# Prologue of a patch-attention kernel: batch 0 alone up to its first score, edge rows copied by ScalarE, first scores split by part

**Profile.** How to read it: one execution, slowest core, us unless ns; L and a number is a source line. 1 busy time by engine, 2 the same in 40 slices (tenths; PEclk the granted TensorE clock), 3 DMA queues, 4 the chain that set the end, 5 groups by cost and what they waited for, 6 DMA issues and landing times.

```text
span 428.3 us, 7232 instructions
## 1 busy us (share of the span) xinstructions
PE 376.6 (88%) x2467; PEld 268.8 (63%) x2467; DVE 328.6 (77%) x585; ACT 263.7 (62%) x601; POOL 238.5 (56%) x222
## 2 busy tenths in 40 slices
PE   1897997798989999977789988999999999999995
PEld 1685786698988798965447644545555555455442
DVE  5976447878888888878685668888888888888833
ACT  2455275488888788875163775655555655645572
POOL 4729422656566647553420046776686668667761
PEclk9999798599999999999996899999999999999999
DMA  4000720620100010100000000000000000000000
GB/s 137 0 2 0 98 62 0 91 69 5 45 25 26 11 41 5 45 2 0 0 2 0 0 2 1 7 2 5 5 6 1 7 6 2 5 5 6 2 5 11
DMA packets 3156, 7.95 MB, mean 19 GB/s; under 512 B 752, under 2 KB 1136, under 8 KB 2960
## 3 DMA queue, kind: packets, MB, share of 16 engines
q1 hardware_dynamic: 3120, 7.49, 8.0%
HBM read 1.47 MB, written 0.59 MB: 5 GB/s over the span
## 4 chain that ended last, share of the span: by engine, by line
PE 57%; DVE 21%; POOL 7%; ACT 7%; issue 6%; DMA 1%; SPq 0%; DVEq 0%; ACTq 0%; POOLq 0%
PE ps L709 11%; PE ps L652 10%; PE ps L692 6%; PE ps L589 5%; PE ps L551 4%; PE ps L576 4%; PE ps L440 3%; POOL rsum L402 3%; POOL prob L383 3%; DVE es L1205 3%; ACT yt L847 3%; DVE small L1184 3%; PE ps L563 2%; DVE small L1116 2%; PE ps L461 2%
## 5 line engine op out<-in xcount | busy, mean ns | idle before, releaser
L1184 DVE TENSOR_REDUCE small<-ps 128x1 f32<-128x512 f32 (+1 forms) x180 | 109.6, 633 | 31.0 <-PE ps L652 30.2
L932 ACT ACTIVATE ex<-ps 128x384 f32<-128x384 f32 x216 | 91.4, 494 | 56.6 <-PE ps L692 56.3
L421 POOL TENSOR_TENSOR es<-ex 128x384 f32<-128x384 f32 x58 | 60.4, 1041 | 78.4 <-PE ps L711 44.5
L652 PE MATMUL ps<-kst,qst 96*128 96x512 f32 (+1 forms) x180 | 74.5, 438 | 1.6 <-DVE small L1184 1.3
L402 POOL TENSOR_TENSOR rsum<-rsum,prob 128x576 f32<-128x576 f32 x36 | 48.8, 1356 | 36.5 <-DVE rsum L1138 36.5
L709 PE MATMUL ps<-ex,vst 128*32 128x384 f32 x432 | 60.9, 497 | 7.8 <-DVE es L1205 7.4
L424 POOL TENSOR_TENSOR es<-es,ex 128x384 f32<-128x384 f32 x58 | 60.3, 1039 | 4.5
L652 PEld LDWEIGHTS ps<-kst,qst 96*128 96x128 f32 x180 | 33.1, 194 | 43.8 <-DVE small L1184 29.7
L711 PE MATMUL ps<-es,wts 128*32 128x384 f32 x144 | 60.0, 498 | 0.0
L692 PE MATMUL ps<-qst,kst 98*128 98x384 f32 x216 | 50.8, 343 | 1.8 <-ACT qst L921 1.8
L383 POOL TENSOR_SCALAR prob<-prob,small 128x576 f32<-128x576 f32 x18 | 32.4, 1798 | 34.9 <-DVE small L1123 34.9
(11 more groups left out here) (147 smaller groups left out, 611.1 us busy)
## 6 DMA issues: line engine op xcount, KB each, us to landing
prob<-prob SPq DMA_DIRECT2D x12, 252.0 KB, 2.8
mrest<-mst SPq DMA_DIRECT2D x6, 144.0 KB, 5.8
wts<-in_w SPq DMA_DIRECT2D x1, 857.5 KB, 5.9
mst<-mst SPq DMA_DIRECT2D x4, 192.0 KB, 4.6
x<-in_x SPq DMA_DIRECT2D x2, 288.0 KB, 4.1
out<-res SPq DMA_DIRECT2D x12, 48.0 KB, 1.5
wh<-wl SPq DMA_DIRECT2D x4, 108.0 KB, 3.9
wrst<-wl SPq DMA_DIRECT2D x6, 36.0 KB, 2.1
```

What stands on the lines that cost most here:

```text
L421: own(nc.gpsimd.tensor_tensor(v, ex[:, k % EX], ex[:, (k + 1) % EX], ALU.add))
L652: mm(ps[:, k % 2, 0:MAXU[u][1]], qst[b][0:96, q0:q0 + P], kst[b][0:96, MAXU[u][0]:MAXU[u][0] + MAXU[u][1]], start=True, stop=True).then_in ...
L932: A(ex[:, k % EX], ps[:, 3 + k % 4, 0:CH], ACT.Exp).then_inc(S["s_exp"], 1)
L1184: V.reduce_max(mx[:, n % 2, t, u:u + 1], ps[:, k % 2, 0:MAXU[u][1]], AX.X).then_inc(S["a_max"], 1)
```

**Old kernel.**

| what | us |
|---|---|
| median of 3 runs | 432.15 (431.18 to 433.54) |
| profiled execution, its own time | 430.13 |
| its span | 428.3 |
| PE busy / DVE busy / ACT busy / POOL busy | 376.6 / 328.6 / 263.7 / 238.5 |

**Computes.**

```python
def _L0_conv_ref(x, W1, b1, a1, W2, b2, a2, Wa, ba, aa, Wd, bd):
    ...
    embed_w = prelu(conv1x1(x, Wa, ba), aa)
    match_in = prelu(conv1x1(x, W1, b1), a1)
    raw_w = extract_patches(embed_w, kernel, s)
    ref = x.reshape(B, C, H // s, s, W // s, s).mean(axis=(3, 5))
    ref = prelu(conv1x1(ref, W2, b2), a2)
    w = extract_patches(ref, k, 1)
    norm = jnp.maximum(jnp.sqrt(jnp.sum(w * w, axis=(2, 3, 4), keepdims=True)), EPS)
    wn = (w / norm).reshape(B, -1, C // 2 * k * k)
    xp = extract_patches(match_in, k, 1).reshape(B, -1, C // 2 * k * k)
    yi = jnp.einsum('blc,bqc->blq', wn, xp)
    yi = jax.nn.softmax(yi * SOFTMAX_SCALE, axis=1)
    ...
    yt = jax.vmap(tconv)(yi, raw_w)
    yd = lax.conv_general_dilated(yt, Wd, (2, 2), ((1, 1), (1, 1)), dimension_numbers=('NCHW', 'OIHW', 'NCHW'))
    ...
x = x + _L0_conv_ref(_gn(x), ...)
x = x + _L1_conv_ref(_gn(x), ...)
```

**Change tried.** The weights that the first products need come by a DMA of their own, issued by ScalarE, and are split first; the rest is split on GpSimd once batch 0's normalised map has its low part. Up to the first score, the engines work on batch 0, except for batch 1's reference map, which moves on TensorE and ScalarE to after the fourth match product. Batch 1's squares, norms and the fold of batch 0's embedding move into steps 0 and 1. The two copies of edge rows go from VectorE to ScalarE (for batch 1, to step 6). The first score waits for the high part of the patches only, and for the low part ahead of its fourth pair of products. GpSimd's work that is needed late (`negi`, `x1` plus bias) moves to step 2. Groups of filler products that TensorE runs while waiting are cut and placed anew.

```diff
+EARLY0, EARLY1 = COLS["b1"][0], COLS["w2", 0][0] + 96
...
-            sp.dma_start(wts[:], w_d).then_inc(S["w_in"], 16)
+            for c0, c1 in ((EARLY1, NWT), (0, EARLY0)):
+                sp.dma_start(wts[:, c0:c1], w_d[:, c0:c1]).then_inc(S["w_in"], 16)
-                sp.wait_ge(S["m_ready"], 3 * (b + 1))
+                sp.wait_ge(S["m_rows"], 2 * (b + 1))
...
+            pool.wait_ge(S["w_high"], 1)
+            e = slice(0, EARLY1 - SPLIT0)
+            nc.gpsimd.tensor_tensor(wsl[:, e], wts[:, SPLIT0:EARLY1], wsh[:, e].bitcast(F32), ALU.subtract).then_inc(S["w_low"], 1)
             pool.wait_ge(S["gn_ready"], 1)
-            pool.wait_ge(S["w_in"], 16)
             nc.gpsimd.tensor_tensor(rstd, veps, wt("mhalf", 0, B * C)[:, 0:1], ALU.pow).then_inc(S["rstd_ready"], 1)
-            pool.wait_ge(S["w_high"], 1)
-            nc.gpsimd.tensor_tensor(wsl[:], wts[:, SPLIT0:NWT], wsh[:].bitcast(F32), ALU.subtract).then_inc(S["w_low"], 1)
-            nc.gpsimd.tensor_scalar(negi[:], wt("ident", 0, SR)[:, 0:SR], -1.0, 1.0, ALU.mult, ALU.mult).then_inc(S["negi"], 1)
-
-            pool.wait_ge(S["g_ready"], 1)
-            own(nc.gpsimd.tensor_scalar(bd6, wt("bd", 0, B * C), 1.0 / 6.0, None, ALU.mult))
-            own.wait()
-            nc.gpsimd.tensor_scalar(x1[:], x1[:], bd6, 1.0, ALU.add, ALU.mult).then_inc(S["xbd_ready"], 1)
+            pool.wait_ge(S["w_high"], 2)
+            pool.wait_ge(S["g_low"], 2)
+            e = slice(EARLY1 - SPLIT0, NSPLIT)
+            nc.gpsimd.tensor_tensor(wsl[:, e], wts[:, EARLY1:NWT], wsh[:, e].bitcast(F32), ALU.subtract).then_inc(S["w_low"], 1)
             for b in range(B):

                 pool.wait_ge(S["ss_ready"], b + 1)
...
+                if b == 0:
+                    pool.wait_ge(S["diag_ready"], 1)
+                    for r in (slice(32, 64), slice(64, 96)):
+                        own(nc.gpsimd.memset(mrest[r].bitcast(F32), 0.0))
+                        own.wait()
...
+                    nc.gpsimd.memset(wrst[1][0:96].bitcast(F32), 0.0).then_inc(S["rest_zero"], 1)
+                    pool.wait_ge(S["rest_zero"], 1)
+            pool.wait_ge(S["m_ready"], 2)
             pool.wait_ge(S["wn_ready"], 1)
             pool.wait_ge(S["half_low"], 1)
             pool.wait_ge(S["sq_ready"], B)
...
+                if step == 2:
+                    nc.gpsimd.tensor_scalar(negi[:], wt("ident", 0, SR)[:, 0:SR], -1.0, 1.0, ALU.mult, ALU.mult)\
+                        .then_inc(S["negi"], 1)
+                    own(nc.gpsimd.tensor_scalar(bd6, wt("bd", 0, B * C), 1.0 / 6.0, None, ALU.mult))
+                    own.wait()
+                    nc.gpsimd.tensor_scalar(x1[:], x1[:], bd6, 1.0, ALU.add, ALU.mult).then_inc(S["xbd_ready"], 1)
                 r = step - SUM_LAG + 1
                 if 0 <= r < NT:
...
+                    pe.wait_ge(S["ss_ready"], b + 1)
...
+                if b:
+                    pe.wait_ge(S["g_copied"], 1)
-                    last = mm(ps[0:SR, 2 * b, 288 + t:289 + t], s3[b][:, SR * t:SR * t + SR], wt("highrow", 0, SR),
+                    last = mm(ps[0:SR, 7 * b, 288 + t:289 + t], s3[b][:, SR * t:SR * t + SR], wt("highrow", 0, SR),
...
             pe.wait_ge(S["w_high"], 1)
-            keep_awake(10, 7)
+            keep_awake(20, 7, 256)
             pe.wait_ge(S["half_ready"], 1)
-            keep_awake(4, 7)
+            keep_awake(8, 7, 256)
             pe.wait_ge(S["w_low"], 1)
             pe.wait_ge(S["zeroed"], 1)
             pe.wait_ge(S["half_low"], 1)
             reference_map(0)
-            reference_map(1)
             pe.wait_ge(S["g_low"], 2)
             for c in range(HL):
                 match(0, c)
                 if c == 3:
                     square_norms(0)
-                if c == 4:
-                    square_norms(1)
+                    pe.wait_ge(S["w_low"], 2)
+                    reference_map(1)
+            broadcast_norms(0)
             embedding(0)
-            broadcast_norms(0)
             pe.wait_ge(S["ref_act"], B)
-            keep_awake(3, 3)
-            fold(0)
+            keep_awake(4, 3)
             pe.wait_ge(S["wn_ready"], 1)
             keep_awake(4, 3)
+            pe.wait_ge(S["m_ready"], 2)
+            keep_awake(4, 3)
             pe.wait_ge(S["wn_high"], 1)
-            keep_awake(4, 3)
-            pe.wait_ge(S["m_ready"], 3)
-            keep_awake(4, 3)
-
-
-            second = {0: lambda: (match(1, 0), match(1, 1)), 1: lambda: (match(1, 2), match(1, 3)),
+            keep_awake(2, 3)
+
+
+            second = {0: lambda: (match(1, 0), match(1, 1), fold(0)), 1: lambda: (square_norms(1), match(1, 2), match(1, 3)),
                       2: lambda: (match(1, 4), match(1, 5)), 3: lambda: (embedding(1), broadcast_norms(1)), 5: lambda: fold(1)}
             for step in range(NT + FINAL_LAG + 1):
                 if step < NT:
@@ -532,10 +540,10 @@
                     b, (t, i) = step // QT, divmod(step % QT, HL)
                     hl = TILE_ORDER[i]
                     if step == QT * b:
-                        pe.wait_ge(S["m_ready"], 3 * (b + 1))
-                        pe.wait_ge(S["w_ready"], b + 1)
-                    if step == 0:
-                        pe.wait_ge(S["ss_ready"], B)
+                        pe.wait_ge(S["m_rows"], 2 * (b + 1))
+                        pe.wait_ge(S["wn_high"], b + 1)
+                    if step == 1:
+                        pe.wait_ge(S["ref_act"], B)
                     if step >= 2:
...
+                        if step == 0 and k == 3:
+                            pe.wait_ge(S["w_ready"], 1)
...
+            def match_rows(b):
+
+                act.wait_ge(S["m_ready"], 2 * (b + 1))
+                nc.scalar.copy(mst[b][0:SR, 0, :, 1:HH], mst[b][0:SR, HL, :, 0:HH - 1]).then_inc(S["m_rows"], 1)
+                nc.scalar.copy(mst[b][0:SR, HL + 1, :, 0:HH - 1], mst[b][0:SR, 1, :, 1:HH]).then_inc(S["m_rows"], 1)
+
...
-            act.wait_ge(S["w_in"], 16)
-            nc.scalar.copy(wsh[:], wts[:, SPLIT0:NWT]).then_inc(S["w_high"], 1)
+            nc.scalar.dma_start(wts[:, EARLY0:EARLY1], w_d[:, EARLY0:EARLY1]).then_inc(S["w_early"], 16)
+            act.wait_ge(S["w_early"], 16)
+            nc.scalar.copy(wsh[:, 0:EARLY1 - SPLIT0], wts[:, SPLIT0:EARLY1]).then_inc(S["w_high"], 1)
+            act.wait_ge(S["w_in"], 32)
+            nc.scalar.copy(wsh[:, EARLY1 - SPLIT0:], wts[:, EARLY1:NWT]).then_inc(S["w_high"], 1)
             act.wait_ge(S["g_ready"], 1)
...
             reference_map(0)
-            reference_map(1)
             for c in range(HL):
                 match(0, c)
+                if c == 3:
+                    reference_map(1)
+                if c == 4:
+                    match_high(0, 0)
+            match_high(0, 1)
+            patches_high(0)
+            match_rows(0)
             embedding(0)
-            match_high(0, 0)
-            match_high(0, 1)
-            fold(0)
-            patches_high(0)
-
-
-            second = {0: lambda: (match(1, 0), match(1, 1)), 1: lambda: (match(1, 2), match(1, 3)),
+
+
+            second = {0: lambda: (match(1, 0), match(1, 1), fold(0)), 1: lambda: (match(1, 2), match(1, 3)),
                       2: lambda: (match(1, 4), match(1, 5)), 3: lambda: (match_high(1, 0), embedding(1)),
-                      4: lambda: match_high(1, 1), 5: lambda: (patches_high(1), fold(1))}
+                      4: lambda: match_high(1, 1), 5: lambda: (patches_high(1), fold(1)), 6: lambda: match_rows(1)}
...
             own.wait()
             moments().then_inc(S["gn_ready"], 1)
-            dve.wait_ge(S["w_in"], 16)
+            dve.wait_ge(S["w_early"], 16)
             for i, name in enumerate(["b1", "b2", "ba", "a1", "a2", "aa"]):
                 last = V.tensor_scalar(negb[:, i:i + 1], wt(name), -1.0, None, ALU.mult)
             last.then_inc(S["neg_ready"], 1)
                 V.tensor_tensor(gst[B * C:P, at_], g[:, r], gst[0:B * C, at_].bitcast(F32), ALU.subtract)\
                     .then_inc(S["g_low"], 1)
-            g_low(0)
             dve.wait_ge(S["half_ready"], 1)
             dve.wait_ge(S["half_high"], 1)
             V.tensor_tensor(hst[B * C:P, 1:L + 1], half[:].rearrange("p a b -> p (a b)"),
                             hst[0:B * C, 1:L + 1].bitcast(F32), ALU.subtract).then_inc(S["half_low"], 1)
+            g_low(0)
             g_low(1)
             dve.wait_ge(S["zeroed"], 1)
                 if f:
                     own.wait()
                     for rows, t, w in ((slice(0, 32), 0, 0), (slice(64, 96), TW - 1, WL - 1)):
-                        last = V.memset(mst[b][rows, 1:HL + 1, t, :, w:w + 1].bitcast(F32), 0.0)
-                        own(last) if w == 0 else last.then_inc(S["m_ready"], 1)
-                    own.wait()
-                    dve.wait_ge(S["m_ready"], 3 * b + 1)
-
-                    V.tensor_copy(mst[b][0:SR, 0, :, 1:HH], mst[b][0:SR, HL, :, 0:HH - 1]).then_inc(S["m_ready"], 1)
```

(43 more changed lines are left out.)

**Predicted.** Up to 80 us, a latency-bound prologue and then TensorE in steps 0 to 3 were taken as the bound, with a ring of engines setting later steps. Terms: -8.5 + 3.4 - 1.7 = -6.8 us, about 425 us; range 420.5 to 429.5 us.

**After the run.** Change in run time: -1.3%.

The changed kernel takes 428.17 us (median of 14 runs, 423.11 to 429.99), the kernel before 431.74 us (14 runs, 430.04 to 435.48). The ratio is 0.9867, with a 95% interval of 0.9835 to 0.9898; it leaves out runs more than 1.5% above the fastest of their kernel, four of the changed kernel's and none of the other's, which is why it is lower than the ratio of the two medians, which lie 3.6 us apart. By the ratio, on 431.74 us, it is 5.7 us faster; 425 us was forecast, with a range of 420.5 to 429.5 us. The profiled execution took 427.84 us, its span is 426.0 us.

The account below looks back on a forecast made before the run.

Parts of the forecast that it names:

- The first match product: Head: with GpSimd idle beside VectorE and the weight split out of the way, it starts some 3 us earlier.
- The last match sum: Before the first score: this sum, which started at 30.9 us before the change, starts about 2 us earlier.
- The first score was to come: From the last match sum's start to the first score: 8 to 9 us for 15.4 us, so near 37.8 us.
- The fold and batch 1's norms in steps 0 and 1: TensorE, steps 0 and 1: the fold (2.33 us) and batch 1's norms (about 1 us) give back 3.4 us.
- The edge copies off VectorE at step 5: Step 5: the copies leave the end of VectorE's chain, where they took 1.37 us and a little more; 1.7 us gained.
- The way to the other side: GpSimd's waiting delays row sums, TensorE's clock drops: steps 4 to 7 lose 8 us and 2 more, 435 us.
- The step that failed: Step 5: edge copies leaving VectorE's chain counted as 1.7 us gained.
- a lead of 8.5 - 3.4 + 1.7 = 6.8 us: Whole kernel: earlier first score 8.5 us, less 3.4 us in steps 0 and 1, plus 1.7 us in step 5.

**Why the prediction was right, and what it missed.**

**The main cause.** The changed kernel is 5.7 us faster by the ratio (0.9867) because its first score comes early: its lead, counted at VectorE's maximum of a step, is 9.5 us at the first of the 36 steps, and 5.5 us of it are left when the steps end. The lead at the first score has two large parts. One is the head without GpSimd's work beside VectorE, 3.3 us: with that work put back (the split of the late weights, the negated identity and the bias on x1), the first match product, the first maximum and step 35 all came 3.3 us later. The other is batch 0's embedding out of the way of the match map's split: with it put back, VectorE stood still 3 us for ScalarE, and the first maximum came 5.3 us later, 3.4 us of them by the order and 2.0 us as filler products, which TensorE runs only to stay busy, and the first score ran at the lower clock. The wait for the patches' low part only ahead of the fourth pair of products (0.7 us) and the copies of batch 0's edge rows on ScalarE (0.4 us) are small. These prices are those of taking single parts out, and need not add up; the weights' own DMA, the later norms of batch 1 and the new groups of filler products were not tried alone. They are read from the steps of one profile each. The times of these kernels (424.44 to 430.40 us with a part put back, 428.17 us without) are too scattered to show them.

**The parts lean on each other.** In the kernel before, the embedding moved late alone made no difference (432.08 us, ratio 1.0005): the next wait, GpSimd's scales for the norms at 34.76 us, let the patches start at 37.09 us, only 0.8 us sooner than before (37.85 us). In the changed kernel the scales are there at 27.64 us and the late embedding pays: the head is 3.2 us shorter, batch 1's squares no longer stand ahead of batch 0's norms in VectorE's list, and GpSimd's six scalings take 2.44 us, for 4.26 us with the embedding moved alone.

**Point by point.** The first match product was to start some 3 us earlier: 3.22 us. The last match sum was to start 2 us earlier: 1.5 us. The first score was to come 8 to 9 us behind it, at 37.8 us: 8.2 us, at 37.62 us on TensorE's timeline. The fold and batch 1's norms in steps 0 and 1 were to give back 3.4 us: the lead falls by 2.97 us from step 0 to step 2. The edge copies off VectorE at step 5 were to bring 1.7 us: the lead grows by 1.68 us from step 5 to step 6. The way to the other side, GpSimd late with the row sums because it waits for batch 1's norms, did not come: from step 4 to step 7 the lead grows from 6.5 to 7.6 us.

**The step that failed** is the one that put down the move of batch 1's edge copies from VectorE to ScalarE as a pure gain of 1.7 us. At step 6 of ScalarE's list the copies end at 75.4 us, and only then do the ten DMAs of batch 1's rows start, which land at 86.8 us; ScalarE's exponential of step 9 may not overwrite their source earlier and waits 2.6 us. From step 10 to step 13 the lead falls by 2.27 us. With the copies one step earlier the wait is gone and the lead does not fall there at all; with the copies back on VectorE it does not fall either, and step 35 comes 0.7 us earlier than in the changed kernel, 1.1 us if counted from the first match product. Part of the 1.7 us was lost sooner still, between the maxima of steps 6 and 8, where the lead falls by 0.53 us. With the copies gone, VectorE's next row sum runs while GpSimd adds up another, until 69.78 us:

```profile
69.16 1.24 DVE L1151 TENSOR_TENSOR rsum<-prob 128x576 f32<-128x576 f32 x1
```

It takes 1.24 us, for 0.73 us in the kernel before. With the copies back on VectorE it is 0.73 us again, and the lead holds from step 6 to step 7 (5.69 and 5.70 us). Moved as they were, the copies on ScalarE were thus no gain in sum.

**What came of the sum, and luck.** The forecast was a lead of 8.5 - 3.4 + 1.7 = 6.8 us. Measured, it is 9.46 - 2.97 + 1.68 - 0.53 - 2.13 = 5.51 us at step 13 (2.13 us is the fall from step 8 to step 13) and 5.55 us at step 35. That the two are near is in part luck: 1.0 us of the 9.46 us was in no term of the forecast, as the first score's products ran at the full clock and not, as in the kernel before, at the lower one (1.80 us for 2.78 us), and it covers part of the 2.7 us that batch 1's edge copies lost unforeseen.

**What the profile's span adds.** The spans differ by 2.3 us only, since after the maximum of the last step the changed kernel's profile needs 3.25 us more for the same instructions. From 190 us on it has 20.5 us at the lower clock, the kernel before 11.5 us. Over the eight profiled kernels, which all run the same code in that part, this rest grows from 245.6 us with 4.7 us at the lower clock to 252.7 us with 27.5 us; a straight line through the eight rises by 0.31 us for each us, and none lies over 0.5 us off it. Each was profiled once, and that the clock is the cause is argued from this line, not shown by an edit. The runs without a profile agree. Each has its span and its mean granted clock on record: through the 14 runs of the changed kernel and 26 runs of the kernel before, from two other sessions, two parallel lines fall by 2.05 us for each 0.01 of the clock, and the changed kernel's lies 5.5 us lower (give or take 0.7 us), which is the lead at step 35. The mean clock is 0.958 for both kernels, so the change itself does not seem to shift it. Those runs of before come from other sessions and from two chips, so a difference between chips can be in the 5.5 us. A single span can thus be some 3 us off, by the clock as it seems.

**What to carry to other kernels.**

Follow a change through a pipelined kernel by one instruction that each step has once, and read the lead step by step: a time with a spread of 1.6% hid here what the steps showed to 0.1 us. When a copy is moved to another engine, ask what it releases (here ten DMAs, one behind the other) and who waits for that, not only whose list gets shorter. And moving one item off a chain with several waits close behind pays only as far as the next wait, so test parts both by taking them out of the new kernel and by putting them alone into the old.

**What the runs showed of the hardware.**

GpSimd working beside VectorE does not slow it by a share: in these rows one of the two waits for the other's whole instruction. Where GpSimd was first, VectorE's operation ended about its own length after GpSimd's. With the split put back, GpSimd ended at 12.12 us and VectorE's sum, begun at 10.30 us, at 13.33 us, where it takes 1.35 us alone; the reference map's low part ended at 17.10 us, 0.6 us after GpSimd's 16.49 us, where it takes 0.75 us alone. By the Trainium skill, page "SBUF — State Buffer", section "Who interferes with whom", a VectorE operation with two inputs in SBUF and a GpSimd operation that reads SBUF exclude each other for the whole instruction; the trace agrees with that (3.03 us for 1.35 us).

It goes the other way as well. VectorE's first low part and GpSimd's bias on x1 in the kernel before, and then that bias in step 2 of the changed kernel, where VectorE was idle:

```profile
14.63 1.35 DVE L974 TENSOR_TENSOR gst<-g,gst 64x1152 fp32r<-64x1152 f32 x1
...
14.79 3.86 POOL L346 TENSOR_SCALAR x<-x,small 64x2304 f32<-64x2304 f32 x1
```

```profile
57.37 2.19 POOL L391 TENSOR_SCALAR x<-x,small 64x2304 f32<-64x2304 f32 x1
```
